# Row maxima of an attention kernel moved from separate products into eight rows of the contraction

### What does this kernel compute?

```python
scores = jnp.einsum('bhqd,bhkd->bhqk', q, k) * scale
scores = jnp.where(mask, scores, jnp.finfo(scores.dtype).min)   # MLA only
attn = jax.nn.softmax(scores, axis=-1)
out = jnp.einsum('bhqk,bhkd->bhqd', attn, v)
```

### What was edited?

The negated maxima are no longer added by products of their own. The contraction gets eight more rows (96 to 103): in the keys they hold a unit row per head, and in the queries the negated maxima of the sequence, the same 8 x 121 block in the columns of every head. VectorE turns its block of maxima (tokens on partitions) by four 32x32 transposes into an intermediate tile and copies that into the eight rows of the query stack, eight times side by side (`max_out`). `score_max` and `row_max` go two steps ahead instead of one, and `scores_by_key` now stands first in a step. GpSimd writes the unit rows once at the start; the eight rows of the stack that the MLA steps use are cleared before each group, since their `score_max` contracts over them too.

```diff
-STACK_R = STACK + len(PAIRS) * DR
+STACK_M = STACK + H
+STACK_R = STACK_M + len(PAIRS) * DR
...
 def scores_by_key(q, unit, b, step):
-    par, mla, n = parity(unit), unit == 0, rows_of(unit)
+    par, mla, n = parity(unit), unit == 0, rows_of(unit, True)
+    pe.wait_ge(max_rows.sem, max_rows.at(q, step + 1))
...
-        if half == 0:
-            pe.wait_ge(max_done.sem, max_done.at(q, step + 1))
-        for h in range(HG):
-            m = pe.matmul(at[:, h * T:(h + 1) * T],
-                          neg_max[b % 2][0:T, half * HG + h:half * HG + h + 1].to_broadcast([T, T]),
-                          ident_b[0:T, 0:T], start=False, stop=True, skip_group_check=True)
...
     for i, (qq, unit, b, step) in enumerate(steps):          # TensorE
-        if i + 1 < len(steps):
-            score_max(*steps[i + 1])
         scores_by_key(qq, unit, b, step)
+        if i + 2 < len(steps):
+            score_max(*steps[i + 2])
...
 def row_max(q, unit, b, step):
     dve.wait_ge(a_done.sem, a_done.at(q, step + 1))
-    dve.wait_ge(b_done.sem, b_done.at(q, step - 1))
+    dve.wait_ge(max_turned.sem, max_turned.at(q, step - 1))
...
+def max_out(q, unit, b, step):
+    dve.wait_ge(max_done.sem, max_done.at(q, step + 1))
+    dve.wait_ge(max_rows.sem, max_rows.at(q, step - 1))
+    for i in range(D // HP):
+        ins = dve.transpose(neg_max_t[b % 2][STACK:128, i * HP:(i + 1) * HP],
+                            neg_max[b % 2][i * HP:(i + 1) * HP, :])
+    ins.then_inc(max_turned.sem, 1)
+    dve.wait_ge(max_turned.sem, max_turned.at(q, step + 1))
+    if unit == 0 and b == 0:
+        dve.wait_ge(rows_clear.sem, rows_clear.at(q, 1))
+    rows = q_stack[parity(unit)][STACK:STACK_M, :].rearrange("p (h c) -> p h c", h=H)
+    dve.tensor_copy(rows[:, :, b * T:(b + 1) * T],
+                    neg_max_t[b % 2][STACK:STACK_M, 0:T].rearrange("p (o t) -> p o t", o=1).to_broadcast(
+                        [H, H, T])).then_inc(max_rows.sem, 1)
...
     for i, (qq, unit, b, step) in enumerate(steps):          # VectorE
-        if 0 < i < len(steps) - 1:
-            row_max(*steps[i + 1])
+        if i + 2 < len(steps):
+            row_max(*steps[i + 2])
         if i:
             norm_ctx(*steps[i - 1])
+        if i + 2 < len(steps):
+            max_out(*steps[i + 2])
         more(unit - 1 if unit else E, b)
...
 def more(e, b):                                               # VectorE
...
+    if ahead and (e, b) == (7, 0):
+        dve.wait_ge(b_done.sem, b_done.at(q, E * G))
+        dve.memset(q_stack[0][STACK:STACK_M, :], 0.0).then_inc(rows_clear.sem, 1)
...
 # GpSimd, at the start, ahead of its first power
+pool.wait_ge(mla_consts, 16 * len(MLA_CONSTS))
+for i, stack in enumerate(k_stack):
+    pool.tensor_copy(stack[STACK:STACK_M, :].rearrange("p (h c) -> p h c", h=H),
+                     ident[STACK:STACK_M, STACK:STACK_M].rearrange("p (h o) -> p h o", o=1).to_broadcast(
+                         [H, H, C])).then_inc(unit_rows, 1)
+    pool.wait_ge(unit_rows, i + 1)
+pool.memset(q_stack[0][STACK:STACK_M, :], 0.0).then_inc(rows_clear.sem, 1)
+pool.wait_ge(rows_clear.sem, rows_clear.at(0, 1))
```

More of the change, by code:

```diff
@@ L148, in build_program @@
         ones = sb("ones", 3 * DH)
-        neg_max = [sb("neg_max0", H, BF16), sb("neg_max1", H, BF16)]
+        neg_max = [sb("neg_max0", HP, BF16), sb("neg_max1", HP, BF16)]
+        neg_max_t = [sb("neg_max_t0", D, BF16), sb("neg_max_t1", D, BF16)]
         h1T = sb("h1T", FC * C)
@@ L179, in build_program @@
         (conv_consts, mla_consts, expert_consts, ffn_consts, zeroed, setup_dve,
-         setup_pe, setup_rs, bias_done, half_done, half_sent) = (
+         setup_pe, setup_rs, bias_done, half_done, half_sent, unit_rows) = (
             ctx.enter_context(nc.semaphore(n))
             for n in ("conv_consts", "mla_consts", "expert_consts", "ffn_consts", "zeroed", "setup_dve", "setup_pe",
-                      "setup_rs", "bias_done", "half_done", "half_sent"))
+                      "setup_rs", "bias_done", "half_done", "half_sent", "unit_rows"))
         s_conv, s_relu, s_bnst = ([Signal(f"{n}{i}") for i in range(SETS)] for n in ("s_conv", "s_relu", "s_bnst"))
@@ L221, in build_program @@
         b_half, exp_half = signals("b_half exp_half", STEPS)
+        max_turned, max_rows = signals("max_turned max_rows", STEPS)
+        rows_clear = Signal("rows_clear")
         (xbo_done, res_done, stats_done, aggr_done, veps_done, rstd_done, zs_done, zsT_done, x1T_done) = signals(
@@ L270, in qk_bias, with rows_of @@
             return col["zero"] if unit == 0 else ecol(("bq", "bk")[side], unit - 1)
-        def rows_of(unit):
-            return STACK_R if unit == 0 else STACK
+        def rows_of(unit, with_max):
+            return STACK_R if unit == 0 else STACK_M if with_max else STACK
         def steps_before(unit):
@@ L361, in stack_rotary @@
                             if pair[side] == part:
-                                sp.dma_start(stack[STACK + i:STACK_R:len(PAIRS), :],
+                                sp.dma_start(stack[STACK_M + i:STACK_R:len(PAIRS), :],
                                              r_part[part][side * HP:side * HP + ROPE, :]).then_inc(rotary_in.sem, 16)
@@ L431, in score_max @@
             def score_max(q, unit, b, step):
-                par, mla, n = parity(unit), unit == 0, rows_of(unit)
+                par, mla, n = parity(unit), unit == 0, rows_of(unit, False)
                 if b == 0:
@@ L438, in score_max @@
                         pe.wait_ge(rotary_in.sem, rotary_in.at(q, rotary_in.n))
+                        pe.wait_ge(rows_clear.sem, rows_clear.at(q, 1))
                 pe.wait_ge(max_done.sem, max_done.at(q, step))
@@ L457, in scores_by_key @@
                     for h in range(HG):
-                        pe.matmul(at[:, h * T:(h + 1) * T], head(k_stack[par], half * HG + h, b, n),
-                                  head(q_stack[par], half * HG + h, b, n), start=h == 0, stop=True,
-                                  skip_group_check=True)
+                        m = pe.matmul(at[:, h * T:(h + 1) * T], head(k_stack[par], half * HG + h, b, n),
+                                      head(q_stack[par], half * HG + h, b, n), start=h == 0, stop=True,
+                                      skip_group_check=True)
                     if mla:
-                        pe.matmul(at, ident_b[0:T, 0:T],
-                                  causal_b[0:T, T:2 * T].rearrange("p (o k) -> p o k", o=1).to_broadcast([T, HG, T]),
-                                  start=False, stop=True, skip_group_check=True)
-                    if half == 0:
-                        pe.wait_ge(max_done.sem, max_done.at(q, step + 1))
-                    for h in range(HG):
-                        m = pe.matmul(at[:, h * T:(h + 1) * T],
-                                      neg_max[b % 2][0:T, half * HG + h:half * HG + h + 1].to_broadcast([T, T]),
-                                      ident_b[0:T, 0:T], start=False, stop=True, skip_group_check=True)
+                        m = pe.matmul(at, ident_b[0:T, 0:T],
+                                      causal_b[0:T, T:2 * T].rearrange("p (o k) -> p o k", o=1).to_broadcast([T, HG, T]),
+                                      start=False, stop=True, skip_group_check=True)
                     m.then_inc(ready.sem, 1)
@@ L603, in first @@
                 score_max(0, 0, 0, 0)
+                score_max(0, 0, 1, 1)
                 for b in range(G):
@@ L606, in first @@
                         pe.wait_ge(bias_done, 1)
-                    if b + 1 < G:
-                        score_max(0, 0, b + 1, b + 1)
                     scores_by_key(0, 0, b, b)
+                    if b + 2 < G:
+                        score_max(0, 0, b + 2, b + 2)
                     if b:
@@ L623, in first @@
                 score_max(0, 1, 0, G)
+                score_max(0, 1, 1, G + 1)
                 pe.wait_ge(q_top.sem, q_top.at(0, 3))
@@ L795, in turn @@
                 tail(E - 1)
+                if ahead:
+                    score_max(n, 1, 1, G + 1)
             all_turns(pe, first, turn)
@@ L1037, in _ @@
                 dve.memset(t_[:, :], 0.0)
+            for t_ in neg_max:
+                dve.memset(t_[:, :], 0.0)
             for i in range(3):
@@ L1091, in row_max @@
                 dve.wait_ge(a_done.sem, a_done.at(q, step + 1))
-                dve.wait_ge(b_done.sem, b_done.at(q, step - 1))
-                dve.tensor_reduce(neg_max[b % 2][0:T, :].rearrange("p (a h) -> p a h", a=2),
+                dve.wait_ge(max_turned.sem, max_turned.at(q, step - 1))
+                dve.tensor_reduce(neg_max[b % 2][0:T, 0:H].rearrange("p (a h) -> p a h", a=2),
                                   psum[0:T, 0:2, 0:C].rearrange("p a (h k) -> p a h k", h=HG),
                                   AX.X, ALU.max, negate=True).then_inc(max_done.sem, 1)
+            def max_out(q, unit, b, step):
[12 more added lines that the diff above has]
```

(15 more changed lines are left out.)

### What did one profiled run look like?

How to read it: one execution, slowest core, us unless ns; L and a number is a source line. 1 busy time by engine, 2 the same in 40 slices (tenths; PEclk the granted TensorE clock), 3 DMA queues, 4 the chain that set the end, 5 groups by cost and what they waited for, 6 DMA issues and landing times.

```text
span 964.4 us, 25233 instructions; the slowest of 8 cores (950.1 to 964.4 us)
## 1 busy us (share of the span) xinstructions
PE 869.9 (90%) x9992; PEld 611.2 (63%) x9992; DVE 570.5 (59%) x1625; ACT 527.6 (55%) x958; POOL 290.7 (30%) x355
## 2 busy tenths in 40 slices
PE   6975667999999999999999998999999999897996
PEld 2432446778785558877865577878754677785443
DVE  2343324776754687776636778766456776564346
ACT  2432136667645566666555676666456666654432
POOL 0002013454510254453302444443113445431001
PEclk9985678999999999999999999999999999998887
DMA  5793104433220133433200333424002242420000
GB/s 120 181 284 131 39 25 107 120 93 97 73 63 1 29 96 84 116 86 104 72 2 13 86 93 86 111 66 114 21 0 63 73 116 75 120 69 1 1 0 11
DMA packets 70796, 73.36 MB, mean 76 GB/s; under 512 B 8199, under 2 KB 67607, under 8 KB 70423
## 3 DMA queue, kind: packets, MB, share of 16 engines
q1 hardware_dynamic: 70391, 71.61, 28.1%
q10 hardware_dynamic: 288, 0.14, 0.1%
HBM read 16.45 MB, written 0.99 MB: 18 GB/s over the span
## 4 chain that ended last, share of the span: by engine, by line
PE 70%; DVE 11%; SPq 8%; ACT 4%; issue 3%; DMA 2%; POOL 1%; POOLq 0%; DVEq 0%; ACTq 0%
PE psum L732 11%; PE psum L783 11%; PE psum L489 9%; PE psum L517 6%; PE psum L406 6%; PE psum L441 6%; SPq L349 5%; PE psum L458 5%; PE psum L468 5%; DVE z_tok L1082 4%; PE psum L498 3%; SPq L362 3%; DVE neg_max L1093 3%; PE psum L530 2%; PE psum L564 2%
## 5 line engine op out<-in xcount | busy, mean ns | idle before, releaser
L822 ACT ACTIVATE probs<-psum 121x484 f32<-121x484 f32 x288 | 151.7, 575 | 107.3 <-PE psum L468 106.6
L1093 DVE TENSOR_REDUCE neg_max<-psum 121x8 bf16<-121x968 f32 x144 | 167.4, 1162 | 52.6 <-PE psum L441 31.9
L1391 POOL TENSOR_TENSOR rstd<-veps,minus_half 121x4 f32<-121x4 f32 x64 | 64.7, 1011 | 306.7 <-DVE veps L1077 306.7
L1005 ACT ACTIVATE h1T<-psum,ecols 128x484 f32<-128x484 f32 x128 | 83.9, 664 | 96.5 <-PE psum L732 93.1
L783 PE MATMUL psum<-h1T,w 128*128 128x484 f32 x256 | 129.5, 594 | 0.0
L732 PE MATMUL psum<-x1T,w 128*128 128x484 f32 x256 | 129.3, 596 | 0.0
L441 PEld LDWEIGHTS psum<-k_stack,q_stack 96*121 96x121 bf16 (+1 forms) x1152 | 82.9, 139 | 58.0 <-issue 29.9
L441 PE MATMUL psum<-k_stack,q_stack 96*121 96x121 bf16 (+1 forms) x1152 | 92.6, 225 | 29.4 <-DVE neg_max L1093 14.3
L458 PE MATMUL psum<-q_stack,k_stack 96*121 96x121 bf16 (+1 forms) x1152 | 113.5, 222 | 0.0
L468 PE MATMUL psum<-ident_b,neg_max 121*121 121x121 bf16 x1152 | 112.7, 221 | 0.8 <-DVE neg_max L1093 0.8
L468 PEld LDWEIGHTS psum<-ident_b,neg_max 121*121 121x121 bf16 x1152 | 91.2, 137 | 3.5 <-DVE neg_max L1093 1.1
(11 more groups left out here) (141 smaller groups left out, 1338.2 us busy)
## 6 DMA issues: line engine op xcount, KB each, us to landing
q_stack<-q_part SPq DMA_DIRECT2D x216, 121.0 KB, 2.4
k_stack<-k_part SPq DMA_DIRECT2D x216, 121.0 KB, 2.4
x1T<-in_x SPq DMA_DIRECT2D x16, 468.8 KB, 4.7
w<-in_w SPq DMA_DIRECT2D x2, 2048.0 KB, 15.7
out<-acc SPq DMA_DIRECT2D x3, 242.0 KB
wo<-in_wo SPq DMA_DIRECT2D x1, 512.0 KB, 5.6
bo_rows<-in_bo_rows SPq DMA_DIRECT2D x1, 512.0 KB, 8.0
wq<-in_wq SPq DMA_DIRECT2D x1, 512.0 KB, 6.6
```

The lines of the kernel that those rows point to most:

```text
L822: act.activation(probs[b % 2][0:T, half * C:(half + 1) * C], psum[0:T, 2 + half, 0:C], ACT.Exp, scale=MLA_SCALE if unit == 0 else EXP_SCAL ...
L1005: act.activation(h1T[:, c * C:(c + 1) * C], bank(c), ACT.Gelu, bias=ecol(f"bf1_{c}", e)).then_inc(gelu1_done.sem, 1)
L1093: dve.tensor_reduce(neg_max[b % 2][0:T, :].rearrange("p (a h) -> p a h", a=2), psum[0:T, 0:2, 0:C].rearrange("p a (h k) -> p a h k", h=HG) ...
L1391: pool.tensor_tensor(dst[0:T, 0:m], src[0:T, 0:m], minus_half[0:T, 0:m], ALU.pow).then_inc(rstd_sig.sem, 1)
```

### How fast was the old version?

| | |
|---|---|
| time, median of 3 runs | 968.37 us (967.27 to 982.94) |
| profiled execution, its own time | 966.19 us |
| its span on the slowest core (core 2) | 964.4 us |
| TensorE (PE) busy | 869.9 us, 90% |
| VectorE (DVE) busy | 570.5 us, 59% |
| ScalarE (ACT) busy | 527.6 us, 55% |
| GpSimd (POOL) busy | 290.7 us, 30% |
| the chain that ended last, PE's share | 70% |
| the chain that ended last, DVE's share | 11% |

### Faster or slower?

The edit cost 10.7% of the run time.

The changed kernel took 1081.99 us (median, 1070.51 to 1102.41); the ratio to the kernel before is 1.107 (95% interval 1.097 to 1.117), so it is 10.7% slower. The ratio compares only executions in which neither die of the chip ran slowed at a lower granted clock; for the changed kernel those took 1070.51 to 1076.72 us. Eight products per step are gone, and the time still grew by more than a hundred microseconds.

The account below looks back on a forecast made before the run. TensorE was taken to bound the attention steps, with the bound moving to VectorE after the change. From 968 us, minus 30 us kept of the saved products, plus 5 us at the start, it forecast 943 us, range 908 to 982.

Parts of the forecast that it names:

- 47 us more in a stage of 36 steps: Attention steps: VectorE's four transposes, copy and waits on its own results add 1.3 us a step, 47 us in the stretch.
- four tiny operations: VectorE, each attention step: the four small transposes were costed at 0.38 us, the time four tiny operations took.
- the casts: VectorE: casts of 128 and 242 elements took 0.21 and 0.28 us, hence 0.73 us for the 968-element copy.
- VectorE at 156 us: Almost all-attention stretch: VectorE rises from 108.80 to 156 us while TensorE falls to 137, so the bound moves to VectorE.
- window of 160 us: Stretch of almost all attention: some 36 steps, about 4.4 us each; TensorE busy 153.41 us, VectorE 108.80.
- 30 of the 63 us saved on TensorE: Whole kernel: of the 63 us saved on TensorE, 30 us remain after VectorE's added work.
- 63 us of removed products: TensorE, 144 attention steps: eight products fewer per step save 0.44 us each, 63 us, nearly all on the path.
- 5 us added for GpSimd's writes: Kernel start: three GpSimd writes, at worst 9 us each, mostly fit into its idle 67.93 us; 5 us added.
- The way to the other side that I named: Attention steps: copy over 1.1 us, VectorE needs 4.7 us a step, TensorE waits every step: 990 us; slower overall given 0.15.

### Why was the prediction wrong?

**Outcome and main cause.** 943 us were forecast and 1081.99 measured, outside the range and on the other side. The main cause is VectorE's added work: four transposes and a copy in each of 144 steps. The kernel before with only these operations added, their result unread, took 1068.16 us, 10.8% more than before; the changed kernel without them took 953.49 us, 1% less than before.

**The size of the load: right in sum, by luck.** I forecast 47 us more in a stage of 36 steps; it went from 104.59 to 154.94, 50 more. The parts were off and cancelled. The transposes were put at 0.38 us, like four tiny operations, and take 0.86: those overlap, and a transpose begins 0.22 us after the one before, when that has ended. The copy was put at 0.73 from the casts and takes 0.41 alone, 0.61 on the mean. Not counted at all was the norm's operation (`z_tok`), which fell from 0.58 to 0.43 us on the mean.

**The step that failed: the load taken as the length, and held against a window that was too long.** The prediction set VectorE at 156 us against a window of 160 us, and counted 30 of the 63 us saved on TensorE as kept. Two things were wrong in that. The window of 160 us held 36 steps and 13 us outside their stage; the stage with the 36 steps lasts 146.65 us, 4.1 a step and not 4.4. VectorE's 104.59 us in it and the forecast 47 make some 152 (an estimate from these two numbers), more than the whole stage: by its own load the forecast should have come out longer than the time before, by some 5 us a stage and 20 in all. And the length of a stage is not VectorE's work: it became 177.67 us with 154.94 of work. Of the 31.0 us by which this stage grew, 8.3 are VectorE's work beyond the old length, and 22.7 are its idle time. In the trace VectorE's operations stand one behind the other in the kernel's order, and in none of these runs did its idle time in such a stage fall below 21 us; of the 22.7 in the changed kernel 12.4 are waits with a name (for the reciprocal, for products, for GpSimd) and the rest short gaps between its 450 instructions. With only the transposes added to the new order a stage has 23.2 us of idle time left (mean over the cores), and the copy's further 19.4 us of work then lengthen it by 19.1. No run moved the new operations to another place in VectorE's queue, so how much of the 22.7 us a better place would save stays open; the 8.3 it could not save.

**The gain that was counted: too large.** The 63 us of removed products were called nearly all on the path, since TensorE was busy 153 of 160 us. With the new order alone the kernel took 978.35 us; with the products then taken away too, and nothing put in their place on VectorE, 953.49. So they were worth 25 us, not 63. TensorE's busy time falls by 13 us a stage between these two kernels, and the stage by 7 (means over the cores). In the stage without the products TensorE still waits 4.4 us for maxima and 4.3 for norms, where the kernel before waits 2.5 and 2.8; that these waits are the whole of the difference is not shown. In the changed kernel they are worth nothing: with eight products that add zeros put back it took 1077.32 us.

**The start.** Of the 5 us added for GpSimd's writes ahead of its first power little came: they ended before that power was asked for, and it began 0.71 us later than before.

**A term that was missing: the order.** Putting the scores by key first and the maxima two steps ahead costs 1.6% by itself (978.35 against 963.41 us). In points of the time before: order +1.6, products -2.6, VectorE's load +11.7, together the measured +10.7. Taken in another order the terms differ: with the load in place the products are worth nothing.

**The way to the other side that I named** was a copy of over 1.1 us in every step, VectorE at 4.7 us of work a step. It has 4.3 (154.94 / 36), and a step takes 4.9: the time came out slower with less work than that.

**The clock.** The granted clock of the stage fell from 1.00 to 0.87. In one step of the changed kernel TensorE stood still for 2.42 us, waiting for a norm; soon after, at a granted clock of 0.50 (1.2 GHz), eight products took 1.08 us, and two steps before, at 1.00 (2.4 GHz), 0.62. The fall of the clock accompanies the loss, but the loss does not follow it: with the load alone on the kernel before, the clock of the stage was 0.96 (0.93 on the mean of the cores' stages) and the loss the same, and with the zero products put back it rose to 0.91 and the stage stayed at 178 us. How much of VectorE's idle time comes from slower products behind waits, no run shows.

### What carries over to other kernels?

Before work is moved to another engine, add that engine's own waits to its busy time, stage by stage: here 105 us of work plus 50 fitted neither into 147 nor into 156 us, but into 178. Take the length of the stage from a window that holds the steps and nothing else. The busy share of an engine over a stage (here 95%) does not say that all of its work lies on the path; what taking it away is worth shows in a run that takes away nothing but it. The cheapest test of such a move is to add the new work to the old kernel with its result unread: it showed the whole loss in one run.

### What did the runs show of the hardware?

**A copy on VectorE waits for GpSimd.** The copy of 8x968 bf16 elements took 0.41 us in 102 of 144 steps and 1.08 us on the mean in the other 42 (up to 1.32). Each of the 42 began while an operation of GpSimd was running, and ended 0.27 to 0.33 us behind it; nine copies during which GpSimd began its operation took 0.41 all the same. In one step of the changed kernel the copy begins at 225.59, GpSimd's 1.10 us operation runs from 225.39 to 226.49, and the copy ends at 226.77. In the chain that ended last nearly all of this copy is shown as issue and not as VectorE's work. The Trainium skill, "SBUF — State Buffer", section "SBUF: two separate sides", says that VectorE's two-port modes and GpSimd share one pair of ports as an exclusive lock, and whoever comes second stands still for the whole instruction. By that rule a copy that meets GpSimd ends after GpSimd's operation; the trace agrees, at 226.77 behind 226.49. That this copy runs in such a mode no row names. The meeting is a part of the load, not the main cause: without the transposes, and with the copies left in, 981.10 us were measured.

**Four transposes do not overlap.** Each takes 0.205 us and the four 0.86, while four aggregations of 0.157 us take 0.38. The Trainium skill, "VectorE: DVE Perf Modes", section "Two Vector instructions with no wait between them", has a model in which an instruction whose input starts in another quadrant of 32 partitions than the last one's is held until all before it have finished. Each of the four transposes reads another quadrant, and the trace agrees with its 0.22 us from start to start; no run here changed the quadrants.
